# A graph layer that counts edges in transposed windows of 43 destinations, with the neighbour weights applied first

### Which function is being tuned?

```python
s, d = edge_index[0], edge_index[1]          # 40000 edges, d sorted
agg = segment_sum(x[s], d, num_segments=1250)
cnt = segment_sum(ones(40000), d, num_segments=1250)
agg = agg / maximum(cnt, 1.0)[:, None]
h = x @ w_self.T + agg @ w_neigh.T + bias
hn = (h - mean(h)) * rsqrt(var(h) + 1e-5) * gamma + beta
x = layernorm(x + relu(hn))
# then: 4 blocks of conditional layer norm, sparse attention over the same edges
# (scores[e] = q[src] . k[dst], softmax over src), MLP; x = layernorm(x + blocks(x))
```

### What was edited?

Each tile of 128 destinations becomes three windows of 43, 43 and 42. A chunk's matrices are now 128 edges x 128 (source modulo 128) and 128 edges x up to 430 keys, where the key is (destination x 10 + source tile). Their product, with the one-hot of sources as weights, gives the counts transposed already, and every count product is followed by a product of zeros of the same size. The loops' bounds go by window, the tiles are written out one by one instead of in a loop, and the four slots are waited for in pairs. The product y = x W_neigh is made once, ahead of and between the first windows, and split into fp16 halves; the counts then multiply y, and the division by the degree comes when h is formed. The degree comes from products of the counts with ones. The transposes of counts and mean are gone. The low half of the counts moves to GpSimd, from a copy that ScalarE writes; the low half of x's transpose moves from GpSimd to VectorE; gamma and beta move from GpSimd to VectorE; the scaling of the edge scores moves to ScalarE. The weights have places of their own and are loaded without waiting for one another.

```diff
-NSEG = 4
+WINDOW = [(0, 43), (43, 86), (86, 128)]
 ...
 VectorE, one-hots
-                with dve.Fori(bounds[k], bounds[k + 1]) as i:
+                with dve.Fori(before, end) as j:
+                    i = dve.snap(nc.s_assert_within(j + shift, 0, NPAIR - 1, skip_runtime_bounds_check_because="pairs"))
                     for slot in range(SLOTS):
-                        dve.wait_ge(counted, (i + before) * SLOTS + (slot + 1))
-                        dve.tensor_scalar(oh_src[:, slot, :], iota[:], ids[:, 0, bass.ds(i * SLOTS + slot, 1)], None,
-                                          ALU.is_equal)
-                        dve.tensor_scalar(oh_dst[:, slot, :], iota[:, 0:P], ids[:, 1, bass.ds(i * SLOTS + slot, 1)], None,
+                        if slot % 2 == 0:
+                            dve.wait_ge(counted, j * SLOTS + (slot + 2))
+                        dve.tensor_scalar(oh_src[:, slot, :], iota[:, 0:P], ids[:, 0, bass.ds(i * SLOTS + slot, 1)], None, ALU.is_equal)
+                        dve.tensor_scalar(oh_key[:, slot, 0:cols], iota[:, a * NT:b * NT], ids[:, 1, bass.ds(i * SLOTS + slot, 1)], None,
                                           ALU.is_equal).then_inc(onehots, 1)
 ...
 TensorE, counts
-                with pe.Fori(bounds[k], bounds[k + 1]) as i:
+                with pe.Fori(start, end) as j:
                     for slot in range(SLOTS):
-                        pe.wait_ge(onehots, i * SLOTS + (slot + 1))
-                        for a, b in COLS:
-                            last = pe.matmul(p_cnt[:, a:b], oh_dst[:, slot, :], oh_src[:, slot, a:b], start=False, stop=False)
-                        last.then_inc(counted, 1)
+                        if slot % 2 == 0:
+                            pe.wait_ge(onehots, j * SLOTS + (slot + 2))
+                        pe.matmul(count_bank[w][:, 0:cols], oh_src[:, slot, :], oh_key[:, slot, 0:cols], start=False,
+                                  stop=False).then_inc(counted, 1)
+                        pe.matmul(count_bank[w][:, 0:cols], zeros[:, 0:P], zeros[:, 0:cols], start=False, stop=False)
 ...
 TensorE, per tile
-            def turn_mean(u):
-                for k in range(KD):
-                    last = pe.transpose(p_t[:, k * P:(k + 1) * P], mean[:, k * P:(k + 1) * P], ident[:])
-            def turn_counts(t):
-                for s in range(NT):
-                    last = pe.transpose(p_t[:, s * P:(s + 1) * P], c_rows[:, s * P:(s + 1) * P], ident[:])
+            def neighbour_rows(t):     # y = x W_neigh, 12 products; tiles 0 to 3 ahead of the first window
+            def self_rows(t):          # bias and x W_self, 14 products, a bank of its own
+            def degrees(t):
+                for s in range(NT):
+                    for j, c in enumerate((c_hi, c_lo)):
+                        last = pe.matmul(degree_bank, c[0:rows(s), t % 2, s, :], ones[0:rows(s), 0:1], ...)
+            def neighbours(t, part):   # counts x y, two halves of 15 products
+                last = split_matmuls(pe, bank[t % 2][:], [(c_hi[...], c_lo[...]) for s in tiles],
+                                     [(y_hi[...], y_lo[...]) for s in tiles], start=part == 0, stop=part == 1)
+            for t in range(NT + 1):
+                window 0 of t; neighbours(t - 1, 0); window 1 of t; degrees(t - 1); neighbours(t - 1, 1); window 2 of t; self_rows(t)
 ...
 VectorE, per tile
-            c_lo = counts - c_hi; mT_lo = mean - mT_hi; edge scores in two passes
+            edge scores in one pass
+            y_lo (10 in all), xT_lo
+            h = bank * (1 / degree) + self; then two passes for gamma and beta
 GpSimd, per window
+                pool.tensor_tensor(c_lo[:, t % 2, :, a:b], by_src, c_hi[:, t % 2, :, a:b], ALU.subtract).then_inc(c_lo_done, 1)
 ScalarE, per window
+                act.activation(edges[...], by_src[:, :, 0:r], ACT.Ln, bias=tiny[:, 0:1]).then_inc(logs_done, 1)
+                act.activation(c_all[...], count_bank[w][...], ACT.Copy).then_inc(c_copied, 1)
+                act.activation(c_hi[...], by_src, ACT.Copy).then_inc(c_hi_done, 1)
```

More of the change, by code:

```diff
@@ L72, in in_register @@
     return count if isinstance(count, int) else eng.compute_val(count)
[L75 to L80, removed]
 def graph_layer(nc, io, keep):
@@ L169, in graph_layer @@
[L169 to L175, removed]
@@ new lines, in counts_low @@
+            def counts_low(t, w):
+                a, b = WINDOW[w]
+                by_src = c_all[:, w, 0:(b - a) * NT].rearrange("p (c s) -> p s c", s=NT)
+                pool.wait_ge(c_copied, t * WINDOWS + w + 1)
+                pool.wait_ge(c_hi_done, t * WINDOWS + w + 1)
+                pool.tensor_tensor(c_lo[:, t % 2, :, a:b], by_src, c_hi[:, t % 2, :, a:b], ALU.subtract).then_inc(c_lo_done, 1)
+            for t in range(NT + 2):
+                if t < NT:
+                    counts_low(t, 0)
+                if t >= 2:
+                    inverse(1, stat1, rstd1, t - 2)
+                if t < NT:
+                    counts_low(t, 1)
+                    counts_low(t, 2)
+                if 1 <= t <= NT:
+                    inverse(0, stat0, rstd0, t - 1)
@@ L258, in _ @@
[L258 to L260 removed]
+            act.dma_start(b_row[:], io["bias"].rearrange("(a d) -> a d", a=1)).then_inc(ld_vec, 16)
+            for i, v in enumerate((io["gamma"], io["beta"])):
                 act.dma_start(vecs[:, i, :], v.partition_broadcast(P)).then_inc(ld_vec, 16)
[L264 removed]
@@ L275, in _ @@
-            act.wait_ge(e_ready, 1)
-            act.activation(turns[0:CE, :], turns[0:CE, :], ACT.Ln, bias=tiny[0:CE, 1:2]).then_inc(e_ready, 1)
-            act.wait_ge(e_ready, 2)
-            act.activation(turns[0:CE, :], turns[0:CE, :], ACT.Exp, scale=-1.0).then_inc(e_ready, 1)
-            for i in range(2):
-                act.wait_ge(ld_w, 16 * (i + 1))
-                act.activation(w_hi[:, i], stage[:, 0:KD * D].rearrange("p (k d) -> p k d", k=KD), ACT.Copy,
-                               scale=WS).then_inc(ac, 1)
@@ new lines, in _ @@
+            act.wait_ge(padded, 12)
+            for t in range(Y_EARLY):
+                y_high(t)
+            act.wait_ge(angle_ready, 1)
+            act.activation(emb, turns, ACT.Sin, scale=6.283185307179586).then_inc(emb_ready, 1)
+            for t in range(NT + 2):
+                if t < NT:
+                    counts(t, 0)
+                if t == 0:
+                    y_high(4)
+                    y_high(5)
+                    act.wait_ge(z_ready, 1)
+                    act.activation(angles[0:CE, :], noise[0:CE, :], ACT.Exp, scale=-1.0).then_inc(e_ready, 1)
+                    act.wait_ge(e_ready, 1)
+                    act.activation(angles[0:CE, :], angles[0:CE, :], ACT.Ln, bias=tiny[0:CE, 1:2]).then_inc(e_ready, 1)
+                    act.wait_ge(e_ready, 2)
+                    act.activation(angles[0:CE, :], angles[0:CE, :], ACT.Exp, scale=-1.0).then_inc(e_ready, 1)
+                if t >= 2:
+                    output(t - 2)
+                if t < NT:
+                    counts(t, 1)
+                if t == 0:
+                    y_high(6)
+                    y_high(7)
+                if t < NT:
+                    counts(t, 2)
+                if t == 0:
+                    y_high(8)
+                    y_high(9)
+                if t < NT:
+                    self_copy(t)
+                if 1 <= t <= NT:
+                    edge_scores(t - 1)
@@ L427, in layer, with next_keys @@
-            def layer(u):
-                dve.wait_ge(h_done, u + 1)
-                dve.scalar_tensor_tensor(h[:], bank[1][:], 1.0 / WS, vecs[:, 0, :], ALU.mult, ALU.add).then_inc(h_free, 1)
-                dve.wait_ge(h_free, u + 2)
+                return end
+            def next_keys(t, before):
+                count = in_register(dve, before * SLOTS)
+                dve.wait_ge(onehots, count)
+                dve.tensor_scalar(ids[:, 1, :], ids[:, 1, :], float(P * NT), None, ALU.subtract).then_inc(keys_moved, 1)
+                dve.wait_ge(keys_moved, t + 1)
@@ L520, in _ @@
-            dve.wait_ge(ld_vec, 48)
-            dve.wait_ge(padded, 10)
-            dve.memset(degree[:], 0.0).then_inc(h_free, 1)
-            dve.wait_ge(ranges_ready, 1)
-            iteration(0, mid=False, old=False)
-            iteration(1, old=False)
-            with dve.Fori(2, NT) as t:
-                iteration(t)
-            iteration(NT, counts=False)
-            iteration(NT + 1, counts=False, mid=False)
+            before = 0
+            for t in range(NT + 2):
+                if t < NT:
+                    before = window(t, 0, before)
+                if t == 0:
+                    y_low(4)
+                    y_low(5)
+                    dve.wait_ge(ld_f, 160)
+                    dve.wait_ge(f1_done, 1)
+                    dve.tensor_scalar(noise[0:CE, :], p_t[0:CE, 0:NPAD], fb1[:, 0:1], None, ALU.add).then_inc(z_ready, 1)
+                if 1 <= t <= NT:
```

(159 more changed lines are left out.)

473 lines of the change are left out of this document (205 added, 268 removed).

### What does the profiler show before the change?

How to read it: one execution, slowest core, us unless ns; L and a number is a source line. 1 busy time by engine, 2 the same in 40 slices (tenths; PEclk the granted TensorE clock), 3 DMA queues, 4 the chain that set the end, 5 groups by cost and what they waited for, 6 DMA issues and landing times.

```text
span 1794.1 us, 29875 instructions
## 1 busy us (share of the span) xinstructions
PE 1606.6 (90%) x9608; PEld 914.6 (51%) x9609; DVE 1158.1 (65%) x2322; ACT 835.2 (47%) x1118; POOL 721.4 (40%) x614
## 2 busy tenths in 40 slices
PE   0789999998399999899999989999998999999987
PEld 0344444443246666554566655556666554665653
DVE  7788787785554665855565585645557664555665
ACT  2211111212455765644655565455657444556553
POOL 4001111112354544825444473544447434445552
PEclk9999999999599999999999999999999999999999
DMA  5000000000527866701777780057779203688631
GB/s 179 24 1 0 0 0 0 0 0 0 171 56 133 162 131 122 158 7 30 128 136 140 125 183 28 3 113 137 140 130 181 67 1 77 127 156 144 117 93 57
DMA packets 450851, 154.99 MB, mean 86 GB/s; under 512 B 423312, under 2 KB 434314, under 8 KB 450710
## 3 DMA queue, kind: packets, MB, share of 16 engines
q1 hardware_dynamic: 449746, 151.76, 42.0%
q10 hardware_dynamic: 964, 1.51, 0.3%
HBM read 43.18 MB, written 5.18 MB: 27 GB/s over the span
## 4 chain that ended last, share of the span: by engine, by line
PE 49%; DMA 6%; issue 5%; ACT 5%; DVE 4%; POOL 3%; SPq 2%; POOLq 0%; DVEq 0%; ACTq 0%
PE ps L1528 6%; DMA pT<-p 5%; PE ps L64 5%; PE ps L65 4%; PE ps L66 4%; PE psB L1508 4%; PE psA L1508 4%; PE psA L64 3%; PE psA L65 3%; PE psA L66 3%; PE psB L64 2%; PE psB L66 2%; PE psB L65 2%; PE ps L1542 2%; POOL p L1018 2%
## 5 line engine op out<-in xcount | busy, mean ns | idle before, releaser
L1018 POOL TENSOR_TENSOR p<-pr,p 128x1280 f16<-128x1280 f32 x160 | 422.5, 2643 | 444.8 <-ACT p L1144 419.5
L393 DVE TENSOR_SCALAR oh_src<-iota,ids 128x1250 f16<-128x1250 f16 x352 | 191.1, 543 | 69.4 <-PE p_cnt L573 32.6
L573 PE MATMUL p_cnt<-oh_src,oh_dst 128*128 128x512 f16 (+1 forms) x1056 | 210.0, 344 | 27.1 <-DVE oh_dst L395 27.1
L1144 ACT ACTIVATE p<-pr 128x1280 f16<-128x1280 f32 x160 | 203.2, 1270 | 15.7 <-DMA pT<-p 1.8
L1528 PE MATMUL ps<-pT,v 128*128 128x256 f16 (+3 forms) x1600 | 184.3, 270 | 13.7 <-DMA pT<-p 13.5
L1337 DVE SCALAR_TENSOR_TENSOR x<-ps,small,x 128x512 f32<-128x512 f32 (+1 forms) x160 | 119.8, 748 | 99.5 <-PE ps L66 98.5
L1528 PEld LDWEIGHTS ps<-pT,v 128*128 128x128 f16 (+1 forms) x1600 | 154.9, 98 | 49.4 <-issue 22.8
L573 PEld LDWEIGHTS p_cnt<-oh_src,oh_dst 128*128 128x128 f16 x1056 | 88.6, 98 | 145.7 <-DVE oh_dst L395 83.5
L1137 ACT ACTIVATE pr<-psB,small 128x1250 f32<-128x1250 f32 (+1 forms) x80 | 103.9, 1299 | 120.9 <-DVE small L1302 120.9
L1137 ACT ACTIVATE pr<-psA,small 128x1250 f32<-128x1250 f32 x80 | 103.3, 1291 | 104.4 <-DVE small L1302 104.4
L1302 DVE CUSTOM_DVE_ANT_0 psA<-psA,edges 128x1250 f32<-128x1250 f32 x80 | 116.8, 1460 | 45.2 <-PE psA L1508 44.8
(11 more groups left out here) (264 smaller groups left out, 3414.4 us busy)
## 6 DMA issues: line engine op xcount, KB each, us to landing
wstage<-in_m_w SPq DMA_DIRECT2D x16, 512.0 KB
pT<-p SPq DMA_TRANSPOSE x320, 3.6
wstage<-in_w_cond SPq DMA_DIRECT2D x8, 512.0 KB
pT<-in_wv SPq DMA_DIRECT2D x32, 128.0 KB, 3.2
pT<-in_wo SPq DMA_DIRECT2D x32, 128.0 KB, 2.9
wstage<-in_wq SPq DMA_DIRECT2D x6, 512.0 KB
wstage<-in_wk SPq DMA_DIRECT2D x6, 512.0 KB
x_scratch<-x SPq DMA_DIRECT2D x1, 2560.0 KB, 9.0
```

The lines of the kernel that those rows point to most:

```text
L393: dve.tensor_scalar(oh_src[:, slot, :], iota[:], ids[:, 0, bass.ds(i * SLOTS + slot, 1)], None, ALU.is_equal)
L573: last = pe.matmul(p_cnt[:, a:b], oh_dst[:, slot, :], oh_src[:, slot, a:b], start=False, stop=False)
L1018: pool.tensor_tensor(p16[:, n % 2, 1, :], pr[:, n % 2, :], p16[:, n % 2, 0, :], ALU.subtract).then_inc(p16_lo, 1)
L1144: act.activation(p16[:, n % 2, 0, :], pr[:, n % 2, :], ACT.Copy).then_inc(p16_hi, 1)
```

### How fast was the old version?

| what | value |
|---|---|
| time, median of 3 runs | 1795.57 us (1794.03 to 1796.16) |
| profiled execution, time | 1795.91 us |
| profiled execution, span | 1794.1 us |
| PE busy over the span | 1606.6 us (90%) |
| DVE busy over the span | 1158.1 us (65%) |
| ACT busy over the span | 835.2 us (47%) |
| POOL busy over the span | 721.4 us (40%) |
| one-hots of sources, DVE | x352, 191.1 us |
| one-hots of destinations, DVE | x352, 87.1 us |
| count products, PE | x1056, 210.0 us |

### Did it help?

New time over old: 0.9864, so faster.

The changed kernel takes 1771.33 us (median of four runs, 1768.95 to 1775.1) against 1795.87 us beside it. The ratio is 0.9864, with a 95% interval of 0.9841 to 0.9887: faster by 24.5 us, where 55 us were forecast.

What follows compares the result with a forecast made beforehand. TensorE's stream, 90% of the graph-layer stage and closely paced with VectorE, was taken to set the gain: 30 us in counting, some 15 in set-up, 10 in the last tile, 55 off, giving 1740 us, range 1708 to 1770.

Steps and rivals of the forecast that it cites:

- the main term of the forecast: Counting between the first and last one-hot: shorter TensorE stream, 194 to 164 us, takes 30 us off.
- the set-up: Before the first one-hot: most of two 9.9 us VectorE waits beside GpSimd go, some 15 us off.
- the last tile: End of the graph layer: counts and mean are no longer turned there, 10 us off.
- The sum: Whole kernel: 30 us off in counting, some 15 in set-up, 10 in last tile; 55 us off, 1740 us.
- The work of a slot: In the counting: a slot costs VectorE 0.40 us and TensorE 0.38 us, over 432 slots instead of 352.
- The strongest way to the other side: In the counting: VectorE's issue holds a slot over 0.62 us, 53 us more, giving 1803 us; slower had 0.07.

### Why was the prediction wrong in its size?

The direction was right: the change is faster, by 24.5 us. The forecast was 55 us less than before, 1740 us with 1708 as the low and 1770 as the high end, and 1771.33 us lies just outside. But the main term of the forecast came out with the other sign, and what made the kernel faster are the set-up ahead of the counting and the last tile behind it.

**The step that failed is the counting.** It was forecast 30 us shorter and became 10.1 us longer: from VectorE's first one-hot to its last it took 363.7 us before and 373.8 us after. The sum took each engine's own work in a slot and let the saving on TensorE's stream turn up as time. The work of a slot was sized rightly: 432 slots, 0.41 us a slot on VectorE (forecast 0.40) and 0.37 on TensorE (0.38), and VectorE was busy with one-hots for 189 us in the stage instead of 221. TensorE's busy time there fell by 9.7 us only, and 37 us of its products ran at half clock, where the granted clock was 1.00 before. What was not in the sum are waits, which it took to stay as they were. VectorE was idle for 68 us in the counting before and for 110 us after. Two thirds of this increase lie in the first of the ten tiles: that tile took 33.3 us before and 64.0 after, while the other nine together became 20.6 us shorter.

**The main cause is how the two engines now depend on each other, not how much they do in a slot.** Two parts of it were undone one by one. Six of the ten tiles of y = x W_neigh are made between the first windows while VectorE has nothing to do: with eleven of the twelve products of those tiles left out, VectorE's first pass over edge scores, which follows the first tile, came 14.5 us earlier, and the kernel took 8 us less. And the four slots are waited for in pairs, which makes them a ring of two. A quad then takes the round trip of a pair, 1.95 us, where VectorE's own work is 1.63, and at the start of a window VectorE may refill only after TensorE's second product, 0.97 us in. With a wait for each slot instead, nothing else changed, the kernel took 1748.6 us, 22.7 less. In the traces these two edits took 15.1 and 21.3 us off the counting, 36 of the 40 us by which it missed its forecast. They were not run together, and the reordering in the next paragraph took 22.0 us off as well, so that the miss is made of just these two is an inference.

**A third loss is of a kind that was there before as well.** Between the first and second window VectorE finishes the tile two before, while TensorE idles for 2.9 us, and behind the second window VectorE waits 3.4 us for TensorE. With these steps moved behind the second window the kernel took 24.6 us less, and together with a wait for each slot 41.3 us less, 1730 us in all. But in the kernel before TensorE idled for VectorE too, 1.2 and 1.6 us a tile, and VectorE's waits of over 1 us for TensorE came to 31 us, against 38 after. So this order seems to have hidden a gain more than it took one away.

**The forecast of the ends was mis-sized too, both ways.** The set-up gave 9.3 us instead of 15 and the last tile 19.0 instead of 10, so that together they gave 28 where 25 were forecast is luck. In the set-up the two long waits are indeed gone: they were operations of 9.51 and 9.87 us in the trace of the kernel before (start us, duration us), and the second of them takes 0.31 us now.

```profile
25.03 9.43 POOL L228 TENSOR_TENSOR xT_lo<-stage,xT_hi 128x5000 f16<-128x5000 f32 x1 [22.05 <-ACT xT_hi L269]
25.29 9.51 DVE L369 SCALAR_TENSOR_TENSOR spanT<-quad_no,spanT 10x316 f32<-10x316 f32 x1
34.41 10.11 POOL L231 TENSOR_TENSOR x_lo<-x,x_hi 128x5120 f16<-128x5120 f32 x1
34.83 9.87 DVE L370 TENSOR_SCALAR inside<-quad_no 10x316 f32<-10x316 f32 x1
```

GpSimd was subtracting from SBUF beside both. The Trainium skill's page "SBUF — State Buffer" (section "SBUF: two separate sides") says that VectorE and GpSimd share a pair of ports as an exclusive lock for a whole instruction. The trace agrees: the second operation ended at 44.70 us, when GpSimd's subtraction of 10.11 us from 34.41 on had ended. Against that, the low half of x's transpose and four tiles of y now stand ahead of the first one-hot. In the last tile the transposes of counts and mean and the product of the mean with w_neigh no longer stand behind the last one-hot, and the chain there is half as long, 20.8 us instead of 39.9.

**The strongest way to the other side did not happen.** It was that VectorE's issue would hold a slot at over 0.62 us. A slot within a quad came every 0.41 us, and VectorE's idle time put down to issue ahead of one-hots fell from 30.7 to 17.7 us. The 1803 us given for it do not follow from its terms either: 53 us more in the counting and the 25 forecast at the ends make 1824.

**The clock matters less than it looks.** In the counting 37 us of products ran at half clock, 22 us of it behind the gaps of 3 us in which TensorE waits for VectorE ahead of a second window. With these gaps filled with products of zeros 11 us were left, all in the first tile, and that took 3.7 us off the time. A tile whose clock stayed up took 34.8 us, against 35.7 to 36.7 in most others. The products of zeros behind each count product are another matter: without them the granted clock of the counting was 0.80 where it was 0.93, and the kernel took 1780.4 us, by its medians 9 us more, although its runs spread from 1759.6 to 1784.9. In the one tile in which the clock stayed up without them the tile took 31.8 us instead of 34.8. So they are a price of some 3 us a tile, paid to keep the clock.

### What carries over to other kernels?

When two engines pass work through a few slots, the sum needs a third term beside the work of each: how early a freed slot can be refilled, and how far ahead the filling engine can be when a batch starts. The shorter the work of a slot, the more that term weighs, so wait for each slot before making the slots cheaper; whether more slots would do as well was not run. Work that is moved to the front to be done once needs something to run beside it: six tiles of y cost 14 us on the path because VectorE had nothing to do. And look where each engine's other work stands between the batches: the kernel took 25 us less with the same steps of 4 us a tile behind another window.

### What did the runs show of the hardware?

- The start-to-start cost of a one-hot on VectorE was 0.16 us at 128 columns, 0.24 at 430 and 0.45 at 1250, a straight line, so the price of the width between was forecast well from the two ends.
- TensorE's clock fell behind some of the 3 us gaps and not behind others of the same length: behind the gaps that begin at 186.9 and 330.1 us the products ran at half clock, behind those that begin at 259.6 and 402.0 us they did not.
- The turn of VectorE's counted loop shows once instructions are short. With a wait for each slot, a quad's last one-hot of keys was followed by the next quad's first one-hot after 0.48 us instead of 0.24, although TensorE had begun on that slot 1.31 us before and a refill elsewhere in that kernel came 0.61 us behind such a start. In the kernel before, with one-hots of 0.45 us, the turn doesn't show (0.16 us at every slot). How the 0.24 us divide between the branch and the steps that prepare the waits was not separated. The Trainium skill's page "Advanced Engine Details and Errata" (section "Control Flow Timing") gives about 108 ns for a compare-and-branch. The 0.24 us seen here is over twice that.
- VectorE's sum with x took 1.59 us in the eight tiles in which it began beside GpSimd's 1.23 us subtraction, and 0.69 us in the last two, where nothing ran beside it. With VectorE's last steps moved behind the second window it took 0.69 us in every tile. Both operations read SBUF, and the times fit the lock named above.
